# Row scaling on ScalarE, gathers first in the edge groups, and bucket numbering inside the edge loop

### What is the reference?

```python
def _L0_gnn_ref(node_feat, edge_feat, src, dst, ...):     # edge network and node network
    e = relu(edge_feat @ We1 + be1) @ We2 + be2
    msg = relu(node_feat[src] + e)
    out_h = segment_sum(msg, dst, num_segments=2500)
    return relu(((1 + eps) * node_feat + out_h) @ Wn1 + bn1) @ Wn2 + bn2
...
def _gat_head(node_feats, W, a, src, dst, N):             # two heads of 128
    h = node_feats @ W
    logits = (h @ a_l)[src] + (h @ a_r)[dst]
    e = exp(-leaky_relu(logits, 0.2))
    row_sum = segment_sum(e, src, N)
    h_prime = segment_sum(e[:, None] * h[dst], src, N)
    return elu(h_prime / row_sum[:, None])
...
x = x + _L0_gnn_ref(layernorm(x), edge_attr_256, src, dst, ...)
x = x + _L0_ffn_ref(layernorm(x), ...)                    # mixture of experts
x = x + concat(_gat_head x 2)                             # attention over the edges
x = x + _L1_ffn_ref(layernorm(x), ...)
```

### Which lines change?

Attention: VectorE's scaling of the gathered rows becomes eight ScalarE activations per group (four blocks, two heads), each with a scale per partition; the exponentials are written straight into the row's last columns; the full-width one-hots, which ScalarE copied, are made on VectorE; the one-hots are turned two groups ahead; a gather waits for the scaling that read its buffer. Edges: a group on GpSimd begins with two gathers instead of two scatter-adds; on TensorE `edges_out` comes ahead of `gather_same`; all four casts of the hidden layer are on ScalarE, where two were on VectorE; `add_nodes` and `message_low` stand later in VectorE's group, and the slots of a group are found one group later. The numbering by source moves from the node network into the edge loop: the totals at group 24, then one bucket in each of 20 groups; the node network's weights are loaded during the edges.

```diff
@@ BucketSort @@
+    def number_bucket(self, dve, b):
+        nc, chain, slot, tile_f = self.nc, self.m.steps, self.slot, self.tile_f
+        one = slot[:] if b == 0 else self.part_i[:].bitcast(F32)
+        units = self.m.count[0:1, 0:self.units]
+        last = self.last[0:1, b:b + 1]
+        chain.link(nc.vector.scalar_tensor_tensor(one, self.seen[:, b, :], self.off[:, b:b + 1], self.mask[:, b, :], ALU.add, ALU.mult))
+        if b == 0:
+            chain.link(nc.vector.tensor_scalar(tile_f[:], units, last, None, ALU.is_ge))
         else:
...
+            nc.vector.tensor_tensor(slot[:], slot[:], one, ALU.add)
+            chain.link(nc.vector.scalar_tensor_tensor(tile_f[:], units, last, tile_f[:], ALU.is_ge, ALU.add))
...
@@ edge_messages @@
+    numbered = 2 + TILES + 2
...
+                sp.wait_ge(weights_split, 2)
+                sp.dma_start(w1[:], io["Wn1"].rearrange("(k p) h -> p k h", p=P)).then_inc(m.node_weights_in, 16)
+                sp.dma_start(w2[:], io["Wn2"].rearrange("(k p) h -> p k h", p=P)).then_inc(m.node_weights_in, 16)
+                sp.dma_start(m.node_b1[:], io["bn1"]).then_inc(m.node_weights_in, 16)
...
                 def one_group(g, u, first=False, ahead=True):
-                    pool.wait_ge(slot_ready, g + 1)
-                    pool.wait_ge(agg_ready, g + 1)
                     for n in range(G // SUMS):
-                        add_sums(g, u, n, first)
                         if ahead:
                             if n == 0:
                                 pool.wait_ge(node_idx_ready, g + 3)
                                 pool.wait_ge(summed, g + 1)
                             gather_nodes(u, range(n * SUMS, (n + 1) * SUMS))
+                        if n == 0:
+                            pool.wait_ge(slot_ready, g + 1)
+                            pool.wait_ge(agg_ready, g + 1)
+                        add_sums(g, u, n, first)
...
+                            transposes(1 - u, g * 16 + (32 + 32 * u))
+                            edges_out(g + u)
+                            gather_same(g + (u - 1), 1 - u)
+
+                turns(2, numbered)
+                pe.wait_ge(hid_whole, numbered * KH)
+                by_src.order.totals(pe, h_ps)
+                pe.wait_ge(by_src.order.offsets_ready, 1)
+                turns(numbered, tail)
...
             def act_group(g, u, first=0, ahead=True):
                 for c in range(KH):
                     hidden_relu(g, c)
-                    if c == 1 and first != 1:
-                        message_high(g - 1)
-                    if c % 2 == 0:
-                        even_high(g, c)
+                    hidden_high(g, c)
+                if first != 1:
+                    message_high(g - 1)
...
             def hidden_low(g, c):
-                if c % 2 == 0:
-                    nc.vector.wait_ge(even_high_ready, g * (KH // 2) + (c // 2 + 1))
-                else:
-                    nc.vector.wait_ge(hid_whole, g * KH + (c + 1))
-                    nc.vector.tensor_copy(hidh[:, c, :], whole[c][:]).then_inc(odd_high_ready, 1)
-                    nc.vector.wait_ge(odd_high_ready, g * (KH // 2) + (c // 2 + 1))
+                nc.vector.wait_ge(hid_high_ready, g * KH + (c + 1))
...
                 def one_group(g, u, ahead=2, first=False):
...
+                    hidden_low(g, 0)
+                    hidden_low(g, 1)
                     add_nodes(1 - u, g - 1)
                     if ahead > 0:
                         stage_node_idx(1 - u, g + 1)
-                    hidden_low(g, 0)
-                    hidden_low(g, 1)
-                    message_low(g - 1)
                     hidden_low(g, 2)
                     hidden_low(g, 3)
+                    message_low(g - 1)
                     if ahead > 0:
                         eat_low(g + 1)
-                    find_same(u, g, first)
-                    find_slots(u, g, first)
+                    find_slots(1 - u, g - 1, first)
+                    find_same(u, g)
...
+                by_src.order.offsets(dve, h_ps)
+                for g in range(numbered, numbered + TILES):
+                    one_group(g, g % 2)
+                    by_src.order.number_bucket(dve, g - numbered)
+                by_src.order.write_out(dve)
...
@@ node_mlp @@
-                by_src.order.number(dve)
...
@@ attend_edges @@
...
+                    if begun(g, RB):
+                        pool.wait_ge(scaled, g - (RB - 1))
...
+                def one_group(g, v):
+                    u = v % 2
+                    if left(g, 1, groups):
+                        source_scores(g + 1, 1 - u)
+                    if left(g, 2, groups):
+                        turn_hots(g + 2, u)
+                    scatter(g, u, begun(g, 2))
...
-                    nc.scalar.activation(hot[u][:], hot16[u][:], ACT.Copy).then_inc(hot_ready, 1)
...
+                def scale_rows(g, u, v):
+
+                    act.wait_ge(e_ready, g + 1)
+                    for j in range(G):
+                        for h in range(HEADS):
+                            part = slice(h * HEAD_C, (h + 1) * HEAD_C)
+                            last = nc.scalar.activation(w[u][:, j, part], got[v][:, j, part], ACT.Copy, scale=w[u][:, j, DIM + h:DIM + h + 1])
+                    last.then_inc(scaled, 1)
...
+                def one_hots_whole(g, u):
+                    if begun(g, 2):
+                        dve.wait_ge(scattered, g - 1)
+                    for j in range(G):
+                        last = nc.vector.tensor_scalar(hot[u][:, j, :], m.count16[:, 0:LANES],
+                                                       r.lane[:, bass.DynSlice(g * G + j, 1)], None, ALU.is_equal)
+                    last.then_inc(hot_ready, 1)
...
-                def scale_rows(g, u, v):
-
-                    dve.wait_ge(e_ready, g + 1)
-                    nc.vector.tensor_tensor(w[u][:, :, 0:DIM].rearrange("p j (h c) -> p j h c", h=HEADS),
-                                            got[v][:, :, 0:DIM].rearrange("p j (h c) -> p j h c", h=HEADS),
-                                            e[u][:].unsqueeze(3).to_broadcast([P, G, HEADS, HEAD_C]), ALU.mult)
-                    nc.vector.tensor_copy(w[u][:, :, DIM:ROW], e[u][:]).then_inc(scaled, 1)
...
                 def one_group(g, v, first=False, start=False):
                     u = v % 2
...
+                    if left(g, 2, groups):
+                        one_hots(g + 2, u)
                     if left(g, RB, groups):
                         stage_idx(g + RB, v)
+                    if left(g, 1, groups):
+                        logits(g + 1, 1 - u, (v + 1) % RB)
                     if not start:
                         accumulate(g - 1, 1 - u, first)
                     if left(g, 1, groups):
-                        logits(g + 1, 1 - u, (v + 1) % RB)
+                        one_hots_whole(g + 1, 1 - u)
```

More of the change, by code:

```diff
@@ L238, in __init__ @@
         self.tile_f = sb("tile_f", [1, self.units])
[L239 to L243, removed]
         if self.by_bucket:
-            self.numbers = ctx.enter_context(self.nc.sbuf_tensor(self.name + "_numbers", [LANES, self.buckets // 2, self.cols], F32))
-            self.part = ctx.enter_context(self.nc.sbuf_tensor(self.name + "_part", [LANES, self.cols], F32))
+            self.offsets_ready = sem(name + "_offsets_ready")
+        else:
+            self.sums = ctx.enter_context(nc.psum_tensor(name + "_sums", [P, 2, 512], F32))
     def count(self, dve):
@@ L266, in count_bucket, with totals @@
         nc.vector.tensor_copy(self.mine[:, b:b + 1], self.seen[:, b, self.cols - 1:self.cols]).then_inc(self.counted, 1)
-    def totals(self, pe):
+    def totals(self, pe, sums):
         nc, m, buckets = self.nc, self.m, self.buckets
         pe.wait_ge(self.counted, buckets if self.by_bucket else 1)
-        nc.tensor.matmul(self.sums[0:LANES, 0, 0:buckets], m.before[0:LANES, 0:LANES], self.mine[:], start=True, stop=True)
-        nc.tensor.matmul(self.sums[0:LANES, 1, 0:buckets], m.ones[0:LANES, 0:LANES], self.mine[:], start=True, stop=True).then_inc(self.summed, 1)
@@ L275, in number @@
[L275 to L278, removed]
+        nc.tensor.matmul(sums[0:LANES, 0, 0:buckets], m.before[0:LANES, 0:LANES], self.mine[:], start=True, stop=True)
@@ L279, in number, with offsets @@
+        nc.tensor.matmul(sums[0:LANES, 1, 0:buckets], m.ones[0:LANES, 0:LANES], self.mine[:], start=True, stop=True).then_inc(self.summed, 1)
+    def offsets(self, dve, sums):
+        nc, chain, unit, buckets, nblk, last, off = self.nc, self.m.steps, self.unit, self.buckets, self.nblk, self.last, self.off
         dve.wait_ge(self.summed, 1)
         chain.link(nc.vector.tensor_scalar(self.nblk_i[:], sums[0:LANES, 1, 0:buckets], (unit - 1) / 2, 1 / unit, ALU.add, ALU.mult))
+        chain.link(nc.vector.tensor_copy(off[:], sums[0:LANES, 0, 0:buckets]))
+        if self.by_bucket:
+            nc.vector.sem_inc(self.offsets_ready, 1)
```

(137 more changed lines are left out.)

8 lines of the change are left out of this document (1 added, 7 removed).

### Where does the old version spend its time?

The page is one execution under the profiler, slowest core; times in us unless marked ns, Lnnn a source line. Parts: engine busy times, 40 slices in busy tenths (PEclk is TensorE's granted clock), DMA queues, the critical chain, the costliest instruction groups (busy, mean ns, idle before and its releaser), DMA issues. The chain is left out here.

```text
span 2716.3 us, 46328 instructions
## 1 busy us (share of the span) xinstructions
PE 2088.1 (77%) x13095; PEld 1804.4 (66%) x13096; DVE 1647.1 (61%) x4774; ACT 1007.2 (37%) x1931; POOL 1394.8 (51%) x1131
## 2 busy tenths in 40 slices
PE   2599999999999999955629999990466666662778
PEld 2588888888888888855628888880444444441776
DVE  5477786666666666648464444445655555557774
ACT  1254445545445554432205555550222222221321
POOL 1387887877777877760001111105377777771000
PEclk9799999999999999977759999995777767765888
DMA  6466656666666666642116777762233333342001
GB/s 165 134 131 131 133 120 130 134 132 135 135 128 125 133 130 133 129 86 70 39 41 229 244 243 242 239 220 81 76 92 93 90 89 91 90 84 28 22 10 38
DMA packets 185998, 325.71 MB, mean 120 GB/s; under 512 B 27528, under 2 KB 109037, under 8 KB 185192
## 3 DMA queue, kind: packets, MB, share of 16 engines
q0 software_dynamic: 82080, 141.73, 25.8%
q1 hardware_dynamic: 102962, 181.83, 21.8%
q10 hardware_dynamic: 900, 1.50, 0.2%
HBM read 260.65 MB, written 64.30 MB: 120 GB/s over the span
## 5 line engine op out<-in xcount | busy, mean ns | idle before, releaser
L632 POOL DMA_INDIRECT edge_sums<-edge_agg,edge_slot x316 | 551.3, 1745 | 172.5 <-issue 78.8
L1750 POOL DMA_INDIRECT att_got<-head_table,att_idx x352 | 401.8, 1141 | 125.1 <-issue 107.0
L623 POOL DMA_INDIRECT edge_nf<-node_table,edge_node_idx x316 | 327.3, 1036 | 152.0 <-issue 89.0
L751 ACT ACTIVATE edge_whole<-edge_h_ps,edge_b 128x512 f32<-128x512 f32 x316 | 215.8, 683 | 482.2 <-PE edge_h_ps L468 478.4
L466 PE MATMUL edge_e_ps<-edge_w_high,edge_hid_low 128*128 128x256 f32 x1264 | 357.3, 283 | 0.1
L467 PE MATMUL edge_e_ps<-edge_w_low,edge_hid_high 128*128 128x256 f32 x1264 | 356.9, 282 | 0.0
L468 PE MATMUL edge_e_ps<-edge_w_high,edge_hid_high 128*128 128x256 f32 x1264 | 356.2, 282 | 0.0
L1780 PE MATMUL att_s_ps<-att_w,att_hot 128*125 128x258 f32 x704 | 277.0, 562 | 3.2 <-issue 1.8
L466 PE MATMUL edge_h_ps<-edge_eat_high,edge_w_low 128*128 128x512 f32 x632 | 248.9, 394 | 23.6 <-DVE edge_eat_low L811 23.6
L1361 POOL DMA_INDIRECT moe_rows<-node_table,moe_idx x54 | 51.9, 961 | 396.8 <-DVE moe_idx L1473 396.4
L825 DVE TENSOR_TENSOR edge_pre<-edge_e_ps,edge_nf 128x1024 f32<-128x1024 f32 x79 | 96.8, 1225 | 256.2 <-DMA edge_nf<-node_table,edge_node_idx 208.9
(11 more groups left out here) (344 smaller groups left out, 4424.4 us busy)
## 6 DMA issues: line engine op xcount, KB each, us to landing
moe_w<-in_L_ffn_w_dram SPq DMA_DIRECT2D x162, 512.0 KB, 4.7
edge_ea<-in_edge_attr_dram SPq DMA_DIRECT2D x77, 448.0 KB, 5.1
edge_dst_row<-dst_rows SPq DMA_DIRECT2D x79, 256.0 KB, 4.5
routed<-moe_out SPq DMA_DIRECT2D x54, 128.0 KB, 6.3
att_got<-head_table,att_idx POOLq DMA_INDIRECT x352, 2.8
edge_nf<-node_table,edge_node_idx POOLq DMA_INDIRECT x316
edge_sums<-edge_agg,edge_slot POOLq DMA_INDIRECT x316, 4.8
edge_ea<-in_edge_attr_dram SPq DMA_DIRECT2D x77, 64.0 KB, 5.3
```

The source lines that it names most:

```text
L623: pool.indirect_dma_start(nf[u][:, j, :], None, m.node_table[:, :], bass.IndirectOffsetOnAxis(ap=node_idx[u][:, j:j + 1], axis=0)).then_in ...
L632: pool.indirect_dma_start(m.sums[k][:, :], bass.IndirectOffsetOnAxis(ap=slot[u][:, j:j + 1], axis=0), agg[u][:, j, :], None, compute_op=AL ...
L751: act.activation(whole[c][:], h_ps[:, c % 2, 0:N], ACT.Relu, bias=b1[:, c:c + 1]).then_inc(hid_whole, 1)
L1750: pool.indirect_dma_start(got[v][:, j, :], None, m.head_table[:, :], bass.IndirectOffsetOnAxis(ap=idx[v][:, j:j + 1], axis=0)).then_inc(la ...
```

### How fast was the old version?

| what | before |
| --- | --- |
| median of 3 runs (lowest to highest) | 2723.03 us (2717.11 to 2723.29) |
| profiled execution: its time / its span | 2718.02 us / 2716.3 us |
| TensorE matmul busy | 2088.1 us (77%) |
| VectorE busy | 1647.1 us (61%) |
| GpSimd busy | 1394.8 us (51%) |
| ScalarE busy | 1007.2 us (37%) |
| the edges' middle, 450 to 1150 us | POOL busy 548.87, PE busy 658.98 |
| the attention's middle, 1930 to 2370 us | POOL busy 333.69, PE 282.86, DVE 253.38, ACT 100.12 |

### What was expected?

The prediction took GpSimd to set the pace in attention and edges, with the numbering on the path before the node network. Its terms, 60 + 10 - 5 + 18 = 83 us, gave 2723 - 83 = 2640 us, range 2595 to 2690.

### Did it help?

The edit saved 3.2% of the run time.

The changed kernel takes 2634.87 us (2631.99 to 2635.57), the kernel before 2721.19 us over its four runs: a ratio of 0.9683, 95% interval 0.9666 to 0.9699, 86 us faster. The forecast was 2640 us, with a range of 2595 to 2690.

A forecast was written before the change was run, and what follows sets the result against it.

The forecast's parts named there:

- the attention: Attention stage: VectorE's two-source scaling holds up GpSimd's gathers; moving it to ScalarE saves 60 us, of 67 us at most.
- The full-width one-hots on VectorE: Attention stage: made on VectorE, they may hold some gathers, so 60 us is counted instead of 67 us.
- The edges: Edge stage: GpSimd sets the pace; 10 us from fewer VectorE operations and an earlier start, less 5 us for the numbering.
- The numbering: Ahead of the node network: half its 35.9 us saved, 18 us, the rest becoming a wait; costs 5 us inside the edges.
- The sum: Whole kernel: 60 + 10 - 5 + 18 = 83 us won, taking 2723 us to 2640 us.

### Why was the prediction right?

**The main cause: the attention, 59.6 of 86 us, because VectorE no longer reads two sources from SBUF while GpSimd issues gathers.** The prediction counted 60 us: GpSimd sets the attention's pace, and VectorE's scaling of the gathered rows, which reads two sources from SBUF, holds up a gather that starts beside it. Both halves were tested. With the attention's part of the change alone the kernel took 0.9784 of before (59 us less). With the scaling left on VectorE, equally long, at its place, and only its first source moved from SBUF to PSUM (a tile of ones, which leaves the gathered rows out of the sums), the gathers fell from 1141 to 959 ns and the kernel took 0.9790 of before (54 us less by the medians, 57 by the ratio). So neither ScalarE nor the new order nor the turning two groups ahead is needed for the gain: what counts is where VectorE's sources lie. GpSimd's idle time before the gathers is 125.1 us in both traces, so the shorter gathers (401.8 - 338.6 = 63.2 us) account for the 59.6 us. In the kernel before, the hold can be read in one timeline, behind the scalings that end at 2104.68 and 2111.31 us:

```profile
2103.41 2.12 POOL L1750 DMA_INDIRECT att_got<-head_table,att_idx  x1 [0.30 <-issue]
2103.46 1.22 DVE L1838 TENSOR_TENSOR att_w<-att_got,att_e 128x1024 f32<-128x1024 f32 x1
...
2109.60 0.95 POOL L1750 DMA_INDIRECT att_got<-head_table,att_idx  x1 [0.30 <-issue]
2110.09 1.22 DVE L1838 TENSOR_TENSOR att_w<-att_got,att_e 128x1024 f32<-128x1024 f32 x1
...
2110.85 1.30 POOL L1750 DMA_INDIRECT att_got<-head_table,att_idx  x1 [0.30 <-issue]
```

The first gather starts at about the start of a scaling, the last inside the next; both end 0.84 to 0.85 us after the scaling did (2105.53 and 2112.15 us), nearly a whole gather later. The one at 2109.60 us was already 0.49 us under way when the scaling began, and was not held. The whole trace shows the same: the 85 gathers that start while a scaling runs, or up to 0.10 us ahead of it, end 0.82 to 0.85 us after it and take 66 us more in all than undisturbed ones (the prediction counted 67 us); those that start 0.15 us or more ahead of it are not held. The Trainium skill, page "SBUF — State Buffer", section "SBUF: two separate sides", says that a VectorE operation with two SBUF inputs and a GpSimd operation that reads SBUF exclude each other: the one that starts first has the port pair that they share for its whole length, and the other blocks. A gather reads its indices from SBUF, and these ends agree with that as far as held gathers go; no run here shows a gather that holds up VectorE (all 88 scalings take 1.21 to 1.23 us).

**The full-width one-hots on VectorE were feared as a new hold; they are none that shows.** The prediction took 7 us off the attention's 67 for them. In the changed kernel the gathers take 962 ns on average against 950 ns undisturbed, 352 x 0.012 = 4 us in all, but the longer ones run beside the half-width one-hots that are turned: a gather almost wholly beside those took 1.03 us, one beside the full-width ones 0.95 us.

**The edges: forecast 5 us net, measured 14.4 us.** This term was too small. The prediction took GpSimd for the pace throughout, gave the new order little, and counted 10 us for fewer VectorE operations and an earlier start, less 5 us for the numbering. The start is not earlier: the third group's message sum starts at 133.0 us, against 123.0 us before; why wasn't tried (the changed kernel also loads the node network's weights there). The lag is made up by the 21st group (374.9 against 379.8 us), the lead is 11 us at the 51st (789.3 against 800.7 us), and does not grow again until the last groups. The 14.4 us is of one pair of traces; on another chip the edges' last message sum starts at 1206.6 us with the edges as before and at 1182.7 to 1185.0 us with the changed ones. Windows of before, busy us of TensorE's matmuls, its weight loads, VectorE, ScalarE and GpSimd (instructions), granted clock, DMA share, GB/s:

```profile
124.00:400.00 276.00, 258.82 (x1700) 234.14 (x1698) 210.48 (x520) 133.62 (x178) 221.22 (x155) 0.98 0.62 130
...
750.00:1180.00 430.00, 405.85 (x2697) 368.76 (x2697) 285.02 (x737) 205.72 (x272) 335.12 (x244) 0.98 0.62 128
```

and after:

```profile
124.00:400.00 276.00, 269.06 (x1795) 242.28 (x1795) 203.88 (x516) 163.66 (x220) 226.91 (x162) 0.99 0.68 134
...
750.00:1180.00 430.00, 407.84 (x2679) 364.69 (x2679) 257.41 (x675) 247.46 (x332) 334.42 (x246) 0.99 0.63 126
```

From 124 to 400 us GpSimd (the last engine column) issues 162 indirect DMAs instead of 155 and TensorE 1795 matmuls instead of 1700; from 750 us on it issues 246 instead of 244, the old pace. In the early stretch GpSimd's wait for its own scatter-adds to land fell from 10.5 to 0.9 us.

Part of the gain is the hold again: GpSimd's gathers and scatter-adds take 8.8 us less in all (551.3 + 327.3 against 528.4 + 341.4). In the trace before, 57 scatter-adds start while VectorE makes the low message parts (1.22 us, both sources in SBUF) and take 2.01 us on average; in the changed kernel, where that operation stands later in the group, 18 do. There 55 start beside the low parts of the edge features instead (1.22 us, one source in PSUM), and take 1.60 us.

The other change is on TensorE. Its wait for the low message parts, 68.6 us in the whole stage before,

```profile
PE edge_s_ps L703 <- DVE edge_msg_low L829: 68.6, 36, 6.2
```

is down to one wait of 5.4 us after:

```profile
PE edge_s_ps L715 <- DVE edge_msg_low L843: 5.4, 1, 5.4
```

but new ones have come in:

```profile
PE edge_e_ps L474 <- DVE edge_pre L839: 22.2, 21, 2.0
...
PE edge_e_ps L474 <- DVE edge_hid_low L834: 14.3, 55, 0.3
```

so TensorE waits some 27 us less at these places; from 750 us on, the groups keep the old pace all the same. How much belongs to the casts and how much to the order isn't settled, and the order of the gathers, of the matmuls and of VectorE's operations was never tried by itself. With two of the four casts of each group back on VectorE the kernel was about 13 us slower by the ratios, in intervals that just meet, with GpSimd's busy time in the edges only 3.2 us longer; the trace of that run has the edges' end 8.2 us ahead of a run on the same chip with the edges as before.

**The numbering: forecast 18 us from the move, less 5 us in the edges.** With the numbering alone put back, the stretch from the edges' last message sum to the node network's last transpose was 17 to 18 us longer, and the edges ended no earlier (1184.2 us, against 1185.0 and 1182.7 us with it inside): the move is worth about 17 us there and the 5 us of cost didn't show. The whole kernel was 12 us slower, with intervals that allow some 5 to 20. Nearly half of the numbering's 35.9 us came back as a wait, as forecast: 3.07 us before the first sum and 13.38 us before the third, both for the loads of the edge sums. Between the traces of before and after this stretch shows 13.4 us rather than 17.

**The sum**, 83 us won, came out 3 us from the measured 86; the other 2 us between 2640 and 2634.87 us are the kernel before, whose median was 2723.03 us when the forecast was made and 2721.19 us over four runs. That it is so close is luck: the edges were 9.4 us too low (5 against 14.4) and the node network 4.6 us too high (18 against 13.4), which partly cancel. The term that carried the forecast, 60 us for the attention, was right by itself.

### What carries over to other kernels?

Where GpSimd's indirect DMAs set the pace, look at which of VectorE's operations a long one starts beside: here one with two sources in SBUF held a gather until it ended, and moving one source to PSUM or the operation to ScalarE gave the time back. What counts is the gather's start, not the overlap. A probe meant to measure a hold must fit into the slack of the engine that runs it; otherwise it measures that engine: one more operation of 1.22 us per group slowed the changed kernel with its source in PSUM too, because GpSimd then waited for VectorE. Work taken off the front of a stage can return as a wait for the next thing the stage needs, here nearly half of it, so load what it needs first, or count less.

### What did the runs show of the hardware?

- A VectorE product of 128x1024 elements, added to each group of the changed kernel, made the gathers take 1111 ns on average with both sources in SBUF and left them at 957 ns with one in PSUM, at the same length of 1.21 us.
- In the kernel before, a gather that was 0.10 us or less under way when VectorE's row scaling (both sources in SBUF) began was held to the scaling's end, one that was 0.15 us or more under way was not; held gathers end 0.82 to 0.85 us after the scaling.
- An operation with one source in SBUF can hold too: with two casts per edge group back on VectorE (128x512, 0.44 us), a gather that started 0.04 us into a cast took 1.27 us and ended 0.9 us after it.
- In the changed kernel VectorE stands idle for about 1.46 us ahead of the accumulation in many groups, put down to issue (81.4 us from 1990 to 2400 us, 15.2 us before). The program loads the tiles' numbers into registers there, now behind waits; that this is the reason wasn't tried. It may be why the attention, at 474.3 us, is no shorter than with the scaling still on VectorE from PSUM (472.8 us).
